# Mixer and mixture-of-experts layer on 8 cores: each DRAM-to-DRAM weight cast of 256 rows issued as two transfers of 512 columns

**Profile.** The page is one execution under the profiler, slowest core; times in us unless marked ns, Lnnn a source line. Parts: engine busy times, 40 slices in busy tenths (PEclk is TensorE's granted clock), DMA queues, the critical chain, the costliest instruction groups (busy, mean ns, idle before and its releaser), DMA issues.

```text
span 729.2 us, 16047 instructions; the slowest of 8 cores (713.2 to 729.2 us)
## 1 busy us (share of the span) xinstructions
PE 670.9 (92%) x5778; PEld 451.4 (62%) x5778; DVE 326.0 (45%) x888; ACT 280.8 (39%) x482; POOL 241.0 (33%) x227
## 2 busy tenths in 40 slices
PE   5769899999999899999999788999999999997994
PEld 3455675765766666757666466675747575665561
DVE  5446667868767567676657743110101011214000
ACT  1472732635427227333240212333333334332432
POOL 1261502523336035122231243343334334330403
PEclk8898999999999899999999999999999999998998
DMA  9999999999999999999988938999999999995718
GB/s 196 215 193 196 185 153 110 163 153 122 176 122 143 160 108 138 130 101 157 103 129 96 165 91 255 319 225 273 210 288 210 278 225 263 244 252 149 112 22 131
DMA packets 49285, 126.90 MB, mean 174 GB/s; under 512 B 7584, under 2 KB 7968, under 8 KB 49200
## 3 DMA queue, kind: packets, MB, share of 16 engines
q0 software_dynamic: 30064, 68.22, 65.7%
q1 hardware_dynamic: 18704, 56.75, 28.8%
q10 hardware_dynamic: 432, 0.82, 0.3%
HBM read 132.70 MB, written 58.11 MB: 262 GB/s over the span
## 4 chain that ended last, share of the span: by engine, by line
PE 75%; DMA 7%; ACT 6%; issue 5%; DVE 4%; SPq 1%; POOL 1%; another core or an unknown queue 0%; DVEq 0%; POOLq 0%; ACTq 0%
PE P L731 14%; PE P L695 14%; PE P L747 13%; PE P L651 7%; PE P L707 7%; PE P L536 6%; DMA stage<-wl 5%; PE P L718 2%; DMA wk_st<-wkT 2%; PE P L757 2%; PE P L640 1%; PE P L566 1%; ACT x2T L1139 1%; PE P L590 1%; ACT sq L1105 1%
## 5 line engine op out<-in xcount | busy, mean ns | idle before, releaser
L731 PE MATMUL P<-xst,ew 128*128 128x288 bf16 x1024 | 134.8, 288 | 7.0 <-DVE xst L1034 7.0
L695 PE MATMUL P<-x2T,wgu_sb 128*128 128x256 bf16 x1024 | 121.9, 279 | 3.4 <-issue 2.8
L731 PEld LDWEIGHTS P<-xst,ew 128*128 128x128 bf16 x1024 | 98.4, 99 | 34.5 <-issue 10.3
L695 PEld LDWEIGHTS P<-x2T,wgu_sb 128*128 128x128 bf16 x1024 | 100.2, 100 | 21.0 <-issue 6.2
L747 PE MATMUL P<-ew,hT 128*128 128x512 bf16 x512 | 111.8, 379 | 0.0
L1034 DVE COPY xst<-P 128x1024 bf16<-128x1024 bf16 (+1 forms) x40 | 25.3, 637 | 164.5 <-PE P L718 144.6
L1164 ACT ACTIVATE hT<-P 128x288 bf16<-128x288 f32 x128 | 52.4, 411 | 103.9 <-PE P L731 96.2
L1283 POOL DMA_INDIRECT out<-yb,meta x32 | 50.9, 1590 | 114.1 <-ACT yb L1175 106.9
L1233 POOL TENSOR_TENSOR rstd<-gtmp,mhalf 128x16 bf16<-128x16 f32 x16 | 46.8, 2927 | 125.2 <-DVE gtmp L858 125.2
L747 PEld LDWEIGHTS P<-ew,hT 128*128 128x128 bf16 x512 | 49.9, 98 | 59.0
L1175 ACT ACTIVATE yb<-P,meta 128x512 f32<-128x512 f32 x64 | 44.0, 687 | 69.2 <-PE P L747 69.2
(11 more groups left out here) (139 smaller groups left out, 844.5 us busy)
## 6 DMA issues: line engine op xcount, KB each, us to landing
wbd<-we POOLq DMA_DIRECT2D x48, 512.0 KB
ew<-wbd SPq DMA_DIRECT2D x48, 512.0 KB
xr<-x SPq DMA_DIRECT2D x16, 512.0 KB, 16.6
out<-xr SPq DMA_DIRECT2D x16, 512.0 KB, 21.0
stage<-wl SPq DMA_DIRECT2D x16, 512.0 KB
wgu_sb<-wgu POOLq DMA_DIRECT2D x1, 4096.0 KB, 60.5
x2rd<-x SPq DMA_DIRECT2D x16, 256.0 KB
ew<-we POOLq DMA_DIRECT2D x2, 2048.0 KB, 29.1
```

Source lines behind the costliest of these rows:

```text
L695: mm = e.matmul(bank[:, GT * j:GT * j + GT], wgu[:, 2048 * k + col:2048 * k + col + 128], x2T[g % 2][:, GT * k:GT * k + GT], start=(k == 0 ...
L731: mm = e.matmul(bank[:, 0:HC], ew[e_ % 3][:, 1024 * k + 128 * f_:1024 * k + 128 * f_ + 128], xst[e_ % 2][:, CAP * k + HC * c:CAP * k + HC ...
```

**Timings so far.**

| what | before |
|---|---|
| median of 3 runs (lowest, highest) | 729.63 us (729.19, 732.32) |
| profiled execution: its own time; span of its slowest core, 6 | 730.78 us; 729.2 us |
| spans of the 8 cores | 713.2 to 729.2 us |
| busy PE / DVE / ACT / POOL | 92% / 45% / 39% / 33% |
| GpSimd's DMA queue q0 | 30,064 packets, 68.22 MB, 65.7% of 16 engines' span |
| SyncE's and ScalarE's DMA queues q1 | 18,704 packets, 56.75 MB, 28.8% |
| casts `wbd<-we`: count, one issue on GpSimd, first and last issue | 48, 707 ns (median), 39.4 and 320.0 us |
| chain that ended last: at 49.28 us it runs through a cast's issue | 0.74 us |
| first expert matmul (line 731) on the chain | 444.52 us |

**Reference program.**

```python
# layer 0, x: (8, 2048, 1024) float32; _layernorm over the features
x = x + attention(_layernorm(x))
x = x + ffn(_layernorm(x))

# attention (retention with a decay per head, 16 heads of 64)
q, k, v = xh @ wq, xh @ wk, xh @ wv                 # per head
scores = einsum('bsnd,btnd->bnst', q, k) * D        # D: causal decay
ret = einsum('bnst,btnd->bsnd', scores, v)
norm = group_norm(ret)
gate = x @ w1
out = (silu(gate) + norm) @ w2

# ffn: 8 experts, the best 2 of a softmax for each token, and a shared expert
h = silu(einsum('nd,edf->nef', xf, w1)); ye = einsum('nef,efd->ned', h, w2)
routed = einsum('ne,ned->nd', combine, ye)
shared = sigmoid(xf @ shared_gate_w) * (silu(gate) * up @ shared_down)
out = routed + shared
```

**Change tried.** Each cast of 256 rows by 1024 columns becomes two casts of 256 rows by 512 columns, issued back to back. A row's piece is then 2 KB read and 1 KB written instead of 4 KB and 2 KB. The loads wait for twice the count on the semaphore, since each of the 16 transfers of an expert adds 16.

```diff
@@ GpSimd, step "cast"
                 e_, w_, q = a
                 lo = 8192 * w_ + 2048 * q
                 src = (dwe1, dwe2)[w_][e_, 256 * q:256 * q + 256, :]
-                e.dma_start(out=dwb[e_, :, lo:lo + 2048].rearrange("p (k f) -> p k f", k=2),
-                            in_=by_rows(src)).then_inc(s_cast[e_], 16)
+                to, of = dwb[e_, :, lo:lo + 2048].rearrange("p (k f) -> p k f", k=2), by_rows(src)
+                for h in range(2):
+                    cols = slice(512 * h, 512 * h + 512)
+                    e.dma_start(out=to[:, :, cols], in_=of[:, :, cols]).then_inc(s_cast[e_], 16)
@@ SyncE, step "load" of experts 1 to 6
                 (e_,) = a
-                w.wait_ge(s_cast[e_], 128)
+                w.wait_ge(s_cast[e_], 256)
```

**Forecast.** While the casts run, TensorE was taken to set the pace, with the DMA engines having no spare time either. 729.6 us plus 2 for late issues and 2 for packets gave 733.5 us, range 729 to 750.

**After the run.** The edit cost 5.4% of the run time.

The changed kernel took 769.35 us (median of 4 runs, 765.11 to 773.12) against 729.41 us before in the same comparison: a ratio of 1.0535, 95% interval 1.049 to 1.0579. It is about 40 us slower. Some executions on the second chip, which ran the experiments, fell in a slower state of one die: medians are over all executions, and every ratio compares those outside that state. The profiled execution spans 769.5 us on its slowest core, now core 4; the eight cores span 755.8 to 769.5 us.

A forecast was written before the change was run, and what follows sets the result against it.

The forecast's parts named there:

- Issues on GpSimd: GpSimd's 48 added cast issues, 0.71 us each, fall mostly in idle time; two tight places before norm powers add 1.4 to 2.5 us.
- Cost of a packet beside its bytes: In the casts' DMA queue, 12,288 added packets cost at most 25 ns each, making q0 later by 19 us if paid in full.
- What of that reaches the end: Empty engines at 380 to 390 us and slack before the last scatter absorb queue delay; 0 to 6 us reach the end, 2 taken.
- The rival: Smaller DRAM-to-DRAM cast pieces go worse: at 200 ns per half packet the queue is 81 us late, most showing; no separate chance.
- The chances: For the whole kernel's time: 0.07 faster, 0.42 within 0.5%, 0.51 slower.

**Why the prediction was wrong.**

The main cause: the change doubled the descriptors (one for each piece that a DMA engine moves) that a cast puts into GpSimd's DMA queue. With 451 to 477 of them an engine outstanding, by my count of packets issued and not finished, GpSimd stood still ahead of the next cast, for 8.7 us and then for 49.5; with two later standstills it came to 107.6 us. The powers of the norms, which GpSimd computes between its casts, came late by that much, and TensorE waited for them (29 us at once in line 661). With both powers moved to VectorE the split kernel took 752.23 us (1.0051 of the kernel before on that chip) and the unsplit one 753.75 us (1.0042). With the powers on GpSimd, 48 casts of 512 half rows cost 4.2% there; this change, measured on the first chip, cost 5.35%.

The prediction was 733.5 us with a range up to 750; the time was 769.35.

- **Issues on GpSimd (predicted +1.4 to 2.5 us): the step that failed.** It took an issue to cost 0.71 us whatever stands in the queue, and the 34 us of 48 more as idle time. The price is right for an issue that goes through: still about 0.7 us each, and six casts from 79.94 us end at 84.06 with a power right behind. But it held only while the queue had room. A backlog was seen (the last cast issued at 320 us, the engines empty only in 380 to 390 us) and was used only for when the transfers finish, never for whether the issuer can go on. Counted in descriptors, the backlog of the kernel before peaks at 283 to 301 an engine, and doubling the casts' part of it (272 at that moment) leads past 450.
- **Cost of a packet beside its bytes (predicted at most 25 ns, 19 us of queue time): it held, but by luck.** The casts took 158 to 162 ns for half a packet against 299 to 310 for a whole one, about 18 ns for each added packet, some 14 us of queue time. The bound of 25 ns divided 12.8 us of engine time by 512 rows of 8 bytes, where the records of that stretch have 272 packets under 512 bytes, so by packets it would have been up to 47 ns (before, 420 to 430 us):

```profile
DMA packets 319, 0.13 MB, mean 13 GB/s; under 512 B 272, under 2 KB 272, under 8 KB 317
```

- **What of that reaches the end (predicted 0 to 6 us): nothing visible.** The casts ended at 375 to 384 us before and at 376 to 387 us after.
- **The rival (smaller pieces at 200 ns from DRAM to DRAM, 81 us of queue time): wrong, though its side was right.** A half packet took 158 to 162 ns on the mean of a core, not 200. A slow queue was not the cause.
- **The chances (0.51 slower) had the side by luck**: they stood for 4 us from late issues and packets, not for 40 from a full queue.

What the other runs add: 96 transfers of 128 whole rows cost nothing (0.998), 48 transfers of 512 half rows cost 4.2% with the same standstill of 50 us near 105 us. So it is the descriptors and not the transfers. Whole casts issued earlier, with no power on GpSimd between them, also led to standstills, with up to 469 to 482 descriptors an engine, so it is their number and not their size. Splitting only the last two thirds of the casts cost 4.5% with the standstills moved to between 148 and 314 us.

The Trainium skill, "DMA: Bandwidth & Descriptors", section "SWDGE vs HWDGE vs iDMA", says that GpSimd writes its descriptors into rings in a reserved part of SBUF; by "SBUF — State Buffer", section "SBUF size: 192, 224, or 256?", 16 KiB a partition are reserved for it. At the 16 bytes that the Trainium skill gives for a descriptor ("DMA: Bandwidth & Descriptors", section "Terms") this is an estimate of 1,024 descriptors to a partition. A finite ring agrees with the standstills, the first of which set in at 451 to 477 by my count, but no run here shows the ring itself. That they set in near half of the estimate, and not at it, no run here explains. The Trainium skill also says in "DMA: Bandwidth & Descriptors", section "Anatomy of one DMA — SWDGE (gpsimd) path", that many descriptors can be emitted before the incremental cost shows up; the issues agree as far as they go, with medians of 525, 707 and 744 ns for 128, 256 and 512 rows, four times the rows for 1.4 times the time, until the queue is full.

What stays open is the rule by which a blocked issue goes on. GpSimd did not resume as soon as one transfer's room was free: the long standstill began with 454 to 477 descriptors an engine outstanding and ended at 123 to 141. The later ones of the changed kernel began at 225 to 291, fewer than the 283 to 301 that the kernel before reached without one, and those of the kernel with only the later casts split at 238 to 411. So the number outstanding is not the whole rule. Nor is it chance: on all eight cores the standstills came ahead of the same casts, the 27th, 31st, 63rd and 79th, and with the powers on VectorE ahead of these four too, though other numbers were outstanding. A queue reclaimed in large parts would look so, but this was only argued. How much each standstill costs is open as well: 107.6 us of them cost 40 us.

**What to carry to other kernels.**

When a change multiplies the rows or pieces of DMAs that GpSimd issues, count the descriptors that stand in its queue at the worst moment, and not only the bytes and the issue time; here peaks of 301 and 319 an engine (whole casts, casts divided by rows) were free of trouble and 451 was not. A lower number is no promise either: later standstills set in at 225, and with only the later casts split the first one did at 344. Compute that others wait for should not stand behind bulk DMA issues in the program of the same engine: with no power on GpSimd, 190 us of standstill ahead of casts cost nothing (1.0051 of the kernel before; 1.0042 for the unsplit kernel without powers). If a transfer must be divided, divide it by rows, so that the packets stay as they were and only the semaphores' descriptors are added (ratio 0.998 here).

**What the runs showed of the hardware that was not expected.**

- A DMA issue on GpSimd can hold the engine for 49.5 us, and the profile names no releaser for it: it stands as idle time "<-issue" ahead of the next issue, with GpSimd idle and the DMA engines full.
- Between DRAM and DRAM with a cast, a packet's time is nearly proportional to its bytes here: 299 to 310 ns for 2 KB written, 158 to 162 ns for 1 KB, about 18 ns for the division.
- The standstills of GpSimd come at fixed places of its issue order, the same on all eight cores (ahead of the 27th, 31st, 63rd and 79th half cast). The long one ended with 123 to 141 descriptors an engine left.
- TensorE's granted clock read 1.00 in 124 to 134 us, with 8.00 us of matmuls, 0.63 in 134 to 144 us and 0.50, the lower of its two levels (1.2 and 2.4 GHz), in 144 to 154 us, while it stood. In 154 to 164 us, with 2.80 us of matmuls, it still read 0.50:

```profile
124.00:134.00 10.00, 8.00 (x78) 4.33 (x75) 2.86 (x11) 2.66 (x4) 0.00 (x0) 1.00 1.06 90
134.00:144.00 10.00, 0.00 (x0) 0.00 (x0) 0.00 (x0) 0.00 (x0) 0.00 (x0) 0.63 1.09 115
144.00:154.00 10.00, 0.00 (x0) 0.00 (x0) 0.00 (x0) 0.00 (x0) 0.00 (x0) 0.50 1.07 109
154.00:164.00 10.00, 2.80 (x18) 2.23 (x19) 3.74 (x11) 4.25 (x6) 9.45 (x11) 0.50 1.08 114
```
